# Expert blocks opened in three phases instead of two, an added transfer of empty rows, and the last counts moved between blocks

**Profile.** The page is one execution under the profiler, slowest core; times in us unless marked ns, Lnnn a source line. Parts: engine busy times, 40 slices in busy tenths (PEclk is TensorE's granted clock), DMA queues, the critical chain, the costliest instruction groups (busy, mean ns, idle before and its releaser), DMA issues.

```text
span 266.2 us, 8822 instructions
## 1 busy us (share of the span) xinstructions
PE 239.3 (90%) x2757; PEld 216.3 (81%) x2758; DVE 174.8 (66%) x555; ACT 189.8 (71%) x526; POOL 125.6 (47%) x148
## 2 busy tenths in 40 slices
PE   3799999999998979999988999639989999999970
PEld 1488888888887768888777999629989999999960
DVE  1789993999835545555544577870887666766672
ACT  3979999956699768888745766505767777777740
POOL 6000000130006979999900477777336555445545
PEclk9999999999999999999999999966999999999995
DMA  6657778800049999999946231366755876667410
GB/s 230 177 145 279 287 268 354 320 6 0 2 148 311 345 283 279 303 328 315 276 153 286 92 101 63 86 205 142 228 164 155 281 226 190 218 181 213 133 33 6
DMA packets 54235, 52.00 MB, mean 195 GB/s; under 512 B 4399, under 2 KB 42801, under 8 KB 54082
## 3 DMA queue, kind: packets, MB, share of 16 engines
q1 hardware_dynamic: 51506, 46.65, 57.4%
q0 software_dynamic: 2272, 4.27, 4.6%
q10 hardware_dynamic: 432, 0.79, 0.8%
HBM read 38.14 MB, written 14.00 MB: 196 GB/s over the span
## 4 chain that ended last, share of the span: by engine, by line
PE 52%; DVE 20%; ACT 17%; issue 4%; DMA 3%; POOL 2%; DVEq 0%; SPq 0%; ACTq 0%; POOLq 0%
PE banks L1427 12%; PE banks L1437 11%; PE banks L1320 7%; ACT BR L633 5%; PE banks L1330 4%; PE banks L1385 4%; PE banks L1334 4%; ACT Z L612 3%; PE banks L1307 2%; ACT RE L623 2%; PE banks L1383 2%; ACT CR L596 2%; DVE CR L949 2%; DVE BR L860 2%; DVE BR L862 2%
## 5 line engine op out<-in xcount | busy, mean ns | idle before, releaser
L1249 PE MATMUL banks<-Wx,XT 128*128 128x256 f32 x256 | 62.6, 390 | 1.4 <-DVE Wx L833 1.4
L503 POOL TENSOR_TENSOR Wx<-BR,RE 128x384 f32 (+1 forms) x32 | 47.6, 1529 | 29.2 <-PE banks L1249 26.8
L1249 PEld LDWEIGHTS banks<-Wx,XT 128*128 128x128 f32 x256 | 50.0, 196 | 10.2 <-DVE Wx L833 3.0
L770 ACT ACTIVATE Z<-banks,BR 128x128 f32<-128x128 f32 x156 | 44.5, 367 | 18.2 <-PE banks L1427 18.1
L576 POOL DMA_INDIRECT out<-X x39 | 38.4, 984 | 36.6 <-DVE X L1195 27.8
L1427 PE MATMUL banks<-Z 128*128 128x128 f32 x312 | 43.5, 285 | 0.2 <-ACT Z L759 0.2
L1437 PE MATMUL banks<-BR,Z 128*128 x312 | 41.0, 275 | 0.9 <-DVE X L1178 0.9
L551 POOL DMA_INDIRECT dispatched_rows<-TR,CR x32 | 30.9, 965 | 22.0 <-issue 21.1
L1427 PEld LDWEIGHTS banks<-Z 128*128 128x128 f32 x312 | 40.1, 201 | 0.4 <-issue 0.4
L1437 PEld LDWEIGHTS banks<-BR,Z 128*128 128x128 f32 x312 | 37.8, 192 | 1.1 <-issue 1.1
L1320 PE MATMUL banks<-TR,RE 128*32 128x128 f32 x512 | 21.0, 279 | 2.7 <-issue 1.5
(11 more groups left out here) (211 smaller groups left out, 455.2 us busy)
## 6 DMA issues: line engine op xcount, KB each, us to landing
TR<-kernel_rows SPq DMA_DIRECT2D x32, 512.0 KB, 6.3
Z<-w SPq DMA_DIRECT2D x39, 256.0 KB, 3.0
dispatched_rows<-TR SPq DMA_DIRECT2D x3, 2310.0 KB, 8.6
X<-dispatched_rows SPq DMA_DIRECT2D x39, 66.0 KB, 2.4
XT<-hidden_t SPq DMA_DIRECT2D x10, 256.0 KB, 3.2
RE<-decay_and_turns SPq DMA_DIRECT2D x2, 1024.0 KB, 7.3
BR<-w SPq DMA_DIRECT2D x1, 2048.0 KB, 7.8
dispatched_rows<-TR SPq DMA_DIRECT2D x1, 1848.0 KB, 7.5
```

Source lines behind the costliest of these rows:

```text
L503: nc.gpsimd.tensor_tensor(BC[:, k, 0:LAGS, :].rearrange("p m (s r n) -> p (m s) r n", s=STRIPS, r=2), Btab[:, :, :, :, :, one].rearrange(" ...
L770: last = nc.scalar.activation(HT[:, j, c * P:c * P + P], bank[UP_BANKS[j]][:, c * P:c * P + P], ACT.Relu, bias=B1[:, bass.ds(experts[j] * ...
L1249: last = mm(bank[X_BANKS[k]][:, j * CHAN:(j + 1) * CHAN], XT[:, slot, at:at + CHUNK], Wx[:, tap, :], start=(tap == 0), stop=(tap == TAPS - 1))
```

**Starting point.**

| | before |
|---|---|
| median of 3 runs | 266.97 us |
| profiled execution: time / span | 267.87 us / 266.2 us |
| TensorE matmul busy | 239.3 us (90%) |
| VectorE busy | 174.8 us (66%) |
| ScalarE busy | 189.8 us (71%) |
| GpSimd busy | 125.6 us (47%) |
| mean granted TensorE clock, share of full speed | 0.969 |

**Reference program.**

```
x = hidden_states                                   # [8, 512, 128]
# mixer: projection, causal 4-tap convolution, S4D convolution, gate, projection back
xz = einsum('bld,ed->bel', x, W_in); u, z = split(xz, 2, axis=1)
u = silu(conv(u, conv_w) + conv_b)
k = 2 * einsum('hn,hnl->hl', Ct, exp(dtA * t)).real
y = (irfft(rfft(u, 2L) * rfft(k, 2L))[..., :L] + u * D) * silu(z)
x = layernorm(x + einsum('bhl,dh->bld', y, W_out))
# experts: each token to the best of 8
top = argmax(einsum('bsd,ed->bse', x, gate_w) + gate_b + expert_bias)
for e in range(8):
    h = relu(x @ w1[e] + b1[e])                     # 128 -> 512
    out += (top == e) * (h @ w2[e] + b2[e])         # 512 -> 128
x = layernorm(x + out)
```

**Patch.** Phases: tables come after four quads (blocks 0 to 7), six quads (blocks 8 to 15) and eight quads (blocks 16 to 38). The first is worked out between the quads, one quad earlier than before; the second in four parts behind VectorE's work on blocks 0 to 3, the third behind blocks 4 to 7. TensorE, ScalarE, VectorE and the load queue wait for the table of the phase. The counts of the last two quads, which stood ahead of the first block on TensorE, now stand behind `up` of block 0 and of block 1. One block of empty rows is built by GpSimd and scattered with one indirect transfer ahead of the first quad's.

```diff
-EARLY_QUADS = 5
-EARLY_BLOCKS = 12
+PHASE_QUADS = (4, 6, TILES // 4)
+PHASE_BLOCKS = (0, 8, 16)
+TABLES_READY = (1, 4, 12)
...
             # load queue
-            for n in range(EARLY_QUADS):
+            for n in range(PHASE_QUADS[0]):
                 sp.wait_ge(s_sc[(n + A_BATCH) % BATCH], 64)
             for n in range(4):
                 load_slots(n, rows[n])
             for g in range(4, BLOCKS, 4):
-                if g == EARLY_BLOCKS:
-                    sp.wait_ge(s_be2, 2)
-                    sp.wait_ge(s_first, 2)
-                    for n in range(EARLY_QUADS, QUADS):
+                if g in PHASE_BLOCKS:
+                    phase = PHASE_BLOCKS.index(g)
+                    sp.wait_ge(s_be2, TABLES_READY[phase])
+                    sp.wait_ge(s_first, phase + 1)
+                    for n in range(PHASE_QUADS[phase - 1], PHASE_QUADS[phase]):
                         sp.wait_ge(s_sc[(n + A_BATCH) % BATCH], 64)
...
             # GpSimd, ahead of the dispatch of the quads
+            nc.gpsimd.iota(empty_at, [[0, 1]], base=EMPTY_ROW, channel_multiplier=1)
+            nc.gpsimd.memset(empty_block, 0.0).then_inc(s_last, 1)
+            pool.wait_ge(s_last, 1)
+            nc.gpsimd.memset(empty_block[:, TOKEN_COL:TOKEN_COL + 1].bitcast(U32), NO_TOKEN).then_inc(s_last, 1)
+            pool.wait_ge(s_last, 2)
+            pool.wait_ge(s_fill, 16 * len(FILLS))
+            pool.indirect_dma_start(slots_dram, bass.IndirectOffsetOnAxis(empty_at, 0), empty_block, None)\
+                .then_inc(s_empties, 16)
             for s in range(QUADS):
                 dispatch(s)
+            pool.wait_ge(s_empties, 16)
...
             # VectorE: the table's first part; the others only take their bounds by phase
-            def blocks_by_expert(quads, at):
+            def blocks_by_expert(phase):
+                at, quads, last = PHASE_BLOCKS[phase], PHASE_QUADS[phase], phase == len(PHASE_BLOCKS) - 1
                 if at:
-                    done(ts(taken, c(3)[:, 0:EXPERTS], -1.0, float(EARLY_BLOCKS), ALU.mult, ALU.add))
-                    done(stt(taken, taken, 0.0, blocks, ALU.max, ALU.min))
-                dve.wait_ge(s_pl, quads * 4)
-                done(stt(blocks, free_row, 1.0 / P, full_from[:, 1 if at else 0, :], ALU.mult, ALU.subtract))
+                    new = c(0)[:, 0:EXPERTS] if phase > 1 else taken
+                    done(ts(new, c(3)[:, 0:EXPERTS], -1.0, float(at - PHASE_BLOCKS[phase - 1]), ALU.mult, ALU.add))
+                    done(stt(new, new, 0.0, blocks, ALU.max, ALU.min))
+                    if phase > 1:
+                        done(tt(taken, taken, new, ALU.add))
+                if phase != 1:
+                    dve.wait_ge(s_pl, quads * 4)
+                done(stt(blocks, six_quads if phase == 1 else free_row, 1.0 / P, full_from[:, 1 if last else 0, :], ALU.mult, ALU.subtract))
...
             # VectorE, quad by quad
-                if s - 1 == EARLY_QUADS:
-                    blocks_by_expert(EARLY_QUADS, 0)
+                if s - 1 == PHASE_QUADS[1]:
+                    dve.wait_ge(s_pl, PHASE_QUADS[1] * 4)
+                    done(nc.vector.tensor_copy(six_quads, free_row))
+                if s - 1 == PHASE_QUADS[0]:
+                    blocks_by_expert(0)
...
             # VectorE, block by block
                     moments(new)
-                    if new == 0:
-                        blocks_by_expert(QUADS, EARLY_BLOCKS)
-                    elif new == 1:
-                        experts_of_blocks(EARLY_BLOCKS, BLOCKS + 1)
-                    elif new == 2:
-                        rows_of_kinds(EARLY_BLOCKS, BLOCKS + 1)
-                    elif new == 3:
-                        rows_of_blocks(EARLY_BLOCKS, BLOCKS + 1)
+                    part, which = new % 4, new // 4 + 1
+                    if which < len(PHASE_BLOCKS):
+                        (blocks_by_expert, experts_of_blocks, rows_of_kinds, rows_of_blocks)[part](which)
...
             # TensorE
-                if s != 2:
+                if s != 2 and s != QUADS:
                     count(s)
...
-            count(QUADS + 1)
             transpose_slots(0, 0)
             transpose_slots(0, 1)
             up(0, 0)
+            count(QUADS)
+            transpose_slots(0, 2)
+            up(0, 1)
+            count(QUADS + 1)
             pe.wait_ge(s_ew, 32)
             pe.wait_ge(s_be2, 1)
             pe.wait_ge(s_sq, QUADS * 4)
             pe.wait_ge(s_x1, QUADS)
-            transpose_slots(0, 2)
-            up(0, 1)
             pe.wait_ge(s_pl, QUADS * 4)
             with pe.Fori(0, BLOCKS // ROWS_RING) as r:
-                pe.wait_ge(s_be2, r + 1)
                 for m in range(ROWS_RING):
                     transpose_slots(r, m + 3)
                     up(r, m + 2)
                     if m % 4 == 0:
+                        pe.wait_ge(s_be2, (r * 3 + 1, r * 5 + 1, r * 4 + 4)[m // 4])
                         experts = table_values(pe, bexp, r * ROWS_RING + m, EXPERTS - 1)
                     down(r, m, experts)
```

More of the change, by code:

```diff
@@ L40 @@
 MANY = 1000.0
-EARLY_QUADS = 5
-EARLY_BLOCKS = 12
-assert EARLY_BLOCKS <= 4 * EARLY_QUADS - (EXPERTS - 1) and EARLY_BLOCKS % 4 == 0
+PHASE_QUADS = (4, 6, TILES // 4)
+PHASE_BLOCKS = (0, 8, 16)
+TABLES_READY = (1, 4, 12)
+assert all(end <= 4 * quads - (EXPERTS - 1) and end % 4 == 0 for quads, end in zip(PHASE_QUADS, PHASE_BLOCKS[1:]))
 QUADS = TILES // 4
@@ L67 @@
 X1_RING = 8
-assert EARLY_BLOCKS == ROWS_RING and BLOCKS == 3 * ROWS_RING + 3
+assert BLOCKS == 3 * ROWS_RING + 3
 def wait_past(engine, semaphore, count):
@@ L163, in build @@
         square = RW[:, 2048:2048 + DM]
+        empty_block = RW[:, 2304:2304 + ROW]
+        empty_at = RW[:, 2440:2441].bitcast(U32)
         X1 = TR[:, 0:4 * X1_RING * ROW].rearrange("p (s k c) -> p s k c", s=X1_RING, k=4)
@@ L188, in build @@
         cnt = late(400, 6 * KINDS).rearrange("p (i e) -> p i e", e=KINDS)
+        six_quads = late(460, EXPERTS)
         erow = EN[:, 2192:2200]
@@ L294, in build @@
         s_fill = sem("slots_emptied")
+        s_last = sem("last_empty_rows_ready")
+        s_empties = sem("last_empty_rows_stored")
         s_pl = sem("places_step")
@@ L548, in dispatch @@
                         pool.wait_ge(s_rconst, 1)
-                        pool.wait_ge(s_fill, 16 * len(FILLS))
                     for k in range(4):
@@ L790, in _ @@
             hidden_turn(1, DEEP, True)
-            act.wait_ge(s_be2, 3)
             turns = BLOCKS // DEEP
             with act.Fori(2, turns) as t:
+                act.wait_ge(s_be2, t + 1)
                 hidden_turn(t, DEEP, True)
@@ L1123, in blocks_by_expert, with ends, experts_of_blocks @@
                 done(nc.vector.tensor_tensor_scan(c(2), ones[:, 0:1].to_broadcast([P, KINDS]), c(1), 0.0, ALU.mult, ALU.add))
-            def experts_of_blocks(at, end):
+            def ends(phase):
+                return PHASE_BLOCKS[phase], PHASE_BLOCKS[phase + 1] if phase + 1 < len(PHASE_BLOCKS) else BLOCKS + 1
+            def experts_of_blocks(phase):
+                at, end = ends(phase)
                 count, each_kind, each_block, over, under, rows = kinds_of(at, end)
@@ L1130, in experts_of_blocks, with rows_of_kinds @@
                 done(nc.vector.tensor_reduce(bexpf[:, 0:count], over, AX.X, ALU.add))
-                ts(bexp[:, at:end], bexpf[:, 0:count], EXPERTS - 1.0, None, ALU.min).then_inc(s_be2, 2 if at else 1)
+                ts(bexp[:, at:end], bexpf[:, 0:count], EXPERTS - 1.0, None, ALU.min)\
+                    .then_inc(s_be2, TABLES_READY[phase] - (TABLES_READY[phase - 1] if phase else 0))
                 if at:
                     done(tt(c(4), c(3), c(5), ALU.subtract))
-            def rows_of_kinds(at, end):
+            def rows_of_kinds(phase):
+                at, end = ends(phase)
                 count, each_kind, each_block, over, under, rows = kinds_of(at, end)
@@ L1139, in rows_of_kinds, with rows_of_blocks @@
                 done(tt(c(4), c(4), base, ALU.add))
-            def rows_of_blocks(at, end):
+            def rows_of_blocks(phase):
+                at, end = ends(phase)
                 count, each_kind, each_block, over, under, rows = kinds_of(at, end)
@@ L1146, in rows_of_blocks @@
                 nc.vector.tensor_copy(first_row[:, at:end], bstart[:, 0:count]).then_inc(s_first, 1)
-                dve.wait_ge(s_first, 2 if at else 1)
+                dve.wait_ge(s_first, phase + 1)
             dve.wait_ge(s_yc, GROUPS + LEAD)
@@ L1163, in _ @@
                 normalize_quad(s)
-                if s - 1 == EARLY_QUADS:
-                    blocks_by_expert(EARLY_QUADS, 0)
-                    experts_of_blocks(0, EARLY_BLOCKS)
-                    rows_of_kinds(0, EARLY_BLOCKS)
-                    rows_of_blocks(0, EARLY_BLOCKS)
+                if s - 1 == PHASE_QUADS[1]:
[3 more added lines that the diff above has]
+                    blocks_by_expert(0)
```

(18 more changed lines are left out.)

**Forecast.** It took scatter, load, then TensorE as the path, TensorE pacing blocks at 1.89 us; -2.3 + 5.3 + 0.4 - 0.9 = +2.5 us, likeliest 269.7 us, 8 in 10 between 267.2 and 271.8.

**Effect.** The kernel now needs 2.1% more time.

| | before | after |
|---|---|---|
| median, run on the same chip | 266.37 us (10 runs, 265.68 to 268.22) | 272.29 us (10 runs, 270.83 to 273.42) |
| profiled execution: time / span | 267.87 / 266.2 us | 274.75 / 273.0 us |
| mean granted TensorE clock | 0.969 | 0.962 |

The ratio is 1.0208 with an interval of 1.0176 to 1.0241: slower by 5.9 us, where +2.7 us had been forecast. The profiled execution after (274.75 us) lies above all ten of the timed ones, so the two traces differ by 6.8 us rather than 5.9.

What follows compares the result with a forecast made beforehand.

Steps and rivals of the forecast that it cites:

- TensorE's wait for block 8's rows: At TensorE's sixth pass: rows there 12.4 us after the first residual, wanted at 7.1, a wait of about 5.3 us.
- The first step that failed: Where the experts begin: first load 5.05 us sooner, first residual at about 184.2 instead of 186.50, a gain of 2.3 us.
- the new place of the counts: Ahead of the first `down`: counts behind two blocks' `up`, choice of expert behind that; gain estimated at 2.3 us.
- The second step that failed: On TensorE after the wait for block 8's rows: a fallen clock may add some tenths of a us.
- The third table: On VectorE: working out the third table costs perhaps 0.4 us more through late residuals.
- what was lost before: In the kernel before, block 12 first needed the second table; only about 0.9 us was lost, subtracted in the sum.
- The added transfer of empty rows: On GpSimd ahead of the first quad: the added empty transfer fits into idle time there.

**Why the prediction was right in its direction and wrong in its size.**

**The main cause is TensorE's wait for block 8's rows, and the low clock behind it.** The prediction said that the second table, finished behind VectorE's block 3, comes too late for block 8, which TensorE transposes in its sixth pass. That held: in the traces the wait took 4.2 us and the low clock behind it 2.7. In the kernel before, with its first table cut from 12 blocks to 8 and a matching wait on TensorE, the time went from 266.3 to 273.8 us, with TensorE idle for 5.9 us ahead of block 8; in the changed kernel with the second table worked out ahead of block 0, the wait was gone and the time fell from 272.3 to 268.7 us, which is 3.6 of the 5.9 us lost.

**The wait was put at 5.3 us and was 4.2.** The table's last reduction ended 8.9 us after the first residual (195.98 less 187.12; 9.3 estimated), block 8's load began 1.1 us later (1.1) and took 1.84 us (2.06), and TensorE came for the rows 0.5 us later than estimated.

**The first step that failed: that 2.3 us of the earlier first load reach the first residual.** The load did come 5.3 us sooner, but the first `down` came at 185.17 us against 185.40, and the first residual at 187.12 against 186.50. The limit beneath the load was the last quad's count, and that did not come sooner. Before, TensorE had waited only 0.77 us for the load: it stood just behind that count, which ended at 178.4 us. With the counts put back in the changed kernel, the count came at 177.45 us, as before (177.31), and the first transpose waited for it instead of for the load; the first `down` came at 184.34 us and the time was 271.4 us.

Two things held the count back. The first has no term in the prediction: the first table, one quad sooner on VectorE, delayed a count, TensorE stood still for 1.46 us and the last quad's projection behind that ran at a mean granted clock of 0.57, so that it ended at 174.6 us instead of 171.0. With the second table ahead of block 0 and the first table after five quads instead of four, there was no such stop and the projection took 3.0 us. The second, the new place of the counts, the prediction named but priced too low: they wait for block 0's `up`, VectorE's choice of expert for the last quad begins only after the first of them, and the last count came at 180.71 us, 3.4 us later than before. TensorE idled 1.8 us ahead of it and 1.2 us behind it, and the first pass ran at a granted clock of 0.50, so that it took 1.1 us more than an undisturbed one.

**The second step that failed: "a fallen clock after that wait may add some tenths".** Only those tenths were added for it. Behind the wait TensorE worked from 198.9 to 204.5 us at half its full clock, and those two passes took 6.50 us instead of 3.79: 2.7 us. A low clock where the experts begin was in the rows of before too (0.50 from 179 to 184 us, behind idle stretches of 2.7 and 3.0 us): two `up` took 2.05 and 1.92 us there, against 1.06 later, and that gave the price of another such wait.

**The third table cost 0.15 us and not 0.4.** The likely reason is that the wait for block 8 gave VectorE time to catch up: with the second table ahead of block 0, and no such wait, late residuals cost 2.0 us over the same passes, 1.3 of them in a single wait.

So the forecast sum, -2.3 (the first load sooner) + 5.3 (the wait) + 0.4 (the third table) - 0.9 (what was lost before) = +2.5 us, is in the traces -0.2 for the first `down`, +1.1 for the low clock of the first pass, +4.2 for the wait, +2.7 for the low clock behind it, +0.15 for the third table and -1.2 that had been lost before: +6.7 us in a pair of traces that differ by 6.8, and 5.9 us in the medians. The added transfer of empty rows is no part of it: it was issued at 137.53 us, GpSimd then idled 7.77 us until the first quad's places were there, and the loss also appears in the kernel that lacks it.

What was not taken apart by a run: the 2.4 us by which the changed kernel with its second table ahead is still slower than the kernel before (268.72 against 266.31). Its profiled execution has the same span as the one before, 266.2 us, so the two traces hold no such difference as a whole. From the transposes ahead of the last quad's projection to the eleventh `down` it is 1.1 us longer: 2.0 us of late residuals against 1.2 before, 1.6 us of low clock in the first pass, and a first `down` that came 1.2 us sooner. The changed kernel with its second table ahead and its counts put back as well was not run.

**What to carry to other kernels.**

When a table, an address or a weight is opened in phases, work out for each phase when its first user wants it and when the producer can have it, with the whole way between (here 2.9 us from the table's last reduction to the rows), and not only how soon the first phase can begin. An earlier load is worth no more than the wait that ended with it, 0.8 us in the order of before; the next limit, the last quad's counts, stood right beneath it. And what is worked out sooner pushes back what stood there: the first table, one quad sooner, delayed the last projection by 3.6 us. And to a wait of some microseconds on TensorE add the passes behind it at the lower clock: here 4.2 us of waiting brought another 2.7.

**What the runs showed that was not expected.**

The first scatter of a quad's rows came much sooner behind the added transfer. Before, it came at 149.11 us, 3.35 us after its places had been written by VectorE (145.76); after, where the transfer of the empty rows had gone first, 0.86 us after its places:

```profile
149.11 1.20 POOL L551 DMA_INDIRECT dispatched_rows<-TR,CR  x1 [12.58 <-issue]
```

```profile
137.53 1.20 POOL L581 DMA_INDIRECT dispatched_rows<-RE  x1 [0.77 <-POOL RE L578]
146.50 0.95 POOL L557 DMA_INDIRECT dispatched_rows<-TR,CR  x1 [7.77 <-DVE CR L1119]
```

Both kernels without the transfer have the long gap (3.35 and 3.29 us), and all four with it have the short one (0.86 or 0.87 us). So about 2.5 us came off the first scatter, of which 1.04 us were left at the sixteenth (168.30 to 167.26). The cause stays open: the profile does not show what GpSimd does in that time, the wait for the emptied list moved from the first scatter to the added transfer with the same change, and the added transfer itself, now the first one, began 0.77 us after the instruction ahead of it.

Also new: with the counts behind `up`, opening one quad later cost 5.4 us, about as much as the two first loads lie apart (170.70 and 176.24 us). With the counts in their old place it made hardly a difference: from the transposes ahead of the last quad's projection to the first `down` it is 21.3 us in the kernel before with its first table cut to 8 blocks, which opens at five quads, and 21.2 us in the changed kernel with the counts put back, which opens at four.
